# Operand rows for attention scores: picked by 0/1 matrices on TensorE instead of written to and read back from DRAM

## What was changed

Two constant matrices (`pick_q`, `pick_k`) of zeros and ones are made at the start. For each group of four heads, six matmuls of 256 columns (2 pairs of heads, 3 parts) pick and place the rows of the parts in a `work` bank; one instruction (ScalarE for queries, `qr`; VectorE for self keys, `kr`) copies it to `qx` or `kx`, adding the rows of ones. There are 40 such groups for the queries of ten jobs and 16 for the keys of four self jobs. The stores and reads of these rows go, and so do the GpSimd memsets of `qx`. Cross keys still go through DRAM. The sums of `Job(0, 1)` are kept in `phi` and no longer in `quad_out`; the load of the mask, which goes to `phi` too, comes after they are used. The planner's weights change with it (`LATER` 5 to 1), and so the order of all tasks.

```diff
-LATER = 5
+LATER = 1
+def sums_home(j):
+    return "phi" if j.p == CAUSAL or j == Job(0, B - 1) else "quad_out"
...
-    if name == "kstore":
-        return [("pool", 1.0), ("dma", 4.0)] if cross else [("sp", DMA_ISSUE), ("dma", DMA_LATENCY)]
-    if name == "qstore":
-        return [("sp", 3 * DMA_ISSUE), ("dma", DMA_LATENCY)]
-    if name in ("qspread", "kspread"):
-        return [("pool", 3.0), ("dma", 6.0)] if cross and name == "kspread" else [("sp", 2 * DMA_ISSUE), ("dma", DMA_LATENCY)]
+    if name == "kstore":
+        return [("pool", 1.0), ("dma", 4.0)]
+    if name == "kspread":
+        return [("pool", 1.4), ("dma", 12.0)]
+    if name == "qr":
+        return [("pe", 0.75), ("act", 0.62)]
+    if name == "kr":
+        return [("pe", 0.75), ("dve", 0.7)]
...
-        add("qstore", j, after=[("qsplit", j)])
-        add("qspread", j, after=[("qstore", j)])
+        made = [("qsplit", j)]
+        for quad in range(NQUAD):
+            made = [add("qr", j, quad, after=made)]
...
+                elif name in ("qr", "kr"):
+                    quad = task[2]
+                    if name == "qr":
+                        pe.wait_ge(q_split.sem, q_split.at((j, "part2")))
+                        pick, src = pick_q, q_part
+                    else:
+                        pe.wait_ge(k_split[k].sem, k_split[k].at((j, "part2", 0)))
+                        pick, src = pick_k, k_part[k]
+                    for x in range(2):
+                        for c in range(3):
+                            last = nc.tensor.matmul(banks[0][:, SQ * x:SQ * x + SQ], pick[:, 2 * quad + x, c, :, :], src[:, c, :],
+                                                    start=c == 0, stop=c == 2)
+                    last.then_inc(full[0], 1)
...
+                elif name == "qr":
+                    quad = task[2]
+                    ring.wait_ready(act, fill)
+                    if quad == 0 and j.p:
+                        wait_last_use(act, before(j))
+                    elif quad == 0 and j.b == 0:
+                        act.wait_ge(setup_dve, N_SETUP_DVE)
+                    nc.scalar.activation(qx[j.b][:, 2 * quad:2 * quad + 2, :].rearrange("p h n -> p (h n)"), bank[:], ACT.Identity,
+                                         bias=ones_q[:, 0:1]).then_inc(q_rows.sem, 1)
...
+                elif name == "kr":
+                    quad = task[2]
+                    ring.wait_ready(dve, fill)
+                    old = same_kind_before(j)
+                    if quad == 0 and old is not None:
+                        wait_last_use(dve, old)
+                    nc.vector.tensor_scalar(kx[k, b][:, 2 * quad:2 * quad + 2, :].rearrange("p h n -> p (h n)"), bank[:], ones_k[:, 0:1],
+                                            None, ALU.add).then_inc(k_rows.sem, 1)
...
-                if not set_up and name == "mx":
+                if not set_up and name in ("qr", "kr"):
 
                     pe.wait_ge(setup_pool, N_SETUP_POOL)
+                    pe.wait_ge(setup_dve, N_SETUP_DVE)
...
+            for pick in (pick_q, pick_k):
+                step(nc.vector.memset(pick[:].rearrange("q p c a n -> q (p c a n)").bitcast(F32), 0.0))
...
+            by_pair = ident_bf[:].rearrange("q (d p a) -> q p a d", p=NPAIR, a=2)
+            for pick, order in ((pick_q, Q_PART), (pick_k, K_PART)):
+                for r, c in enumerate(order):
+                    at = PART_ROWS + DK * r
+                    step(nc.vector.tensor_copy(pick[:, :, c, :, at:at + DK], by_pair))
...
-                    for a in range(2):
-                        nc.gpsimd.memset(qx[b][HALF * a:HALF * a + 3, :, :].rearrange("p h n -> p (h n)").bitcast(F32), 0.0)\
-                            .then_inc(max_cleared[b].sem, 1)
```

More of the change, by code:

```diff
@@ L24 @@
 AX_X = mybir.AxisListType.X
+XY = mybir.AxisListType.XY
 CORES = 8
@@ L46 @@
 KEYS = {SELF: SQ, CROSS: SK}
[L50 to L53, removed]
+K_PART = [0, 0, 0, 1, 1, 2]
+Q_PART = [2, 0, 1, 0, 1, 0]
+K_BLOCKS = [slice(0, 3), slice(3, 5), slice(5, 6)]
 HEAD_ROWS = DK * len(K_PART)
@@ L163, in stages @@
         return [("sp", 5 * DMA_ISSUE), ("dma", 4.0)]
+    if name == "load_mask":
+        return [("sp", DMA_ISSUE), ("dma", DMA_LATENCY)]
     if name == "load_ctxn":
@@ L274, in takes @@
     if name == "qc" and t[2] == 0:
-        return ["phi" if j.p == CAUSAL else "quad_out"]
+        return [sums_home(j)]
     if name == "tsu0":
@@ L289, in gives @@
     name, j = t[0], t[1]
-    if name == "qstore":
+    if name == "qr" and t[2] == NQUAD - 1:
         return ["q_full"]
-    if name == "kstore" and t[2] == 2:
+    if name == "kr" and t[2] == NQUAD - 1 or name == "kstore" and t[2] == 2:
         return ["k_full%d" % kind(j)]
@@ L347, in prepare_keys @@
             if label == "rest":
-                done_part = [add("kstore", j, 0, after=parts)]
+                done_part = [add("kstore", j, 0, after=parts)] if kind(j) == CROSS else []
             part = []
@@ L352, in prepare_keys @@
             parts = part
-            if label in ("part1", "part2"):
+            if label in ("part1", "part2") and kind(j) == CROSS:
                 done_part = [add("kstore", j, int(label[4]), after=parts + done_part)]
-        add("kspread", j, after=[("kstore", j, 2)] + ([last_scores(old)] if old else []))
+        if kind(j) == CROSS:
+            add("kspread", j, after=[("kstore", j, 2)] + ([last_scores(old)] if old else []))
+        else:
+            made = parts + ([last_scores(old)] if old else [])
+            for quad in range(NQUAD):
+                made = [add("kr", j, quad, after=made)]
         last = last + ([("qc", old, NQUAD - 1)] if old else [])
@@ L371, in make_plan @@
         add("qsplit", j, after=[("qproj", j)])
-        add("qstore", j, after=[("qsplit", j)])
-        add("qspread", j, after=[("qstore", j)])
-        if same_kind_before(j) is None:
-            add("clear", j, after=[("load_x", Job(0, j.b))] + ([("kspread", Job(0, B - 1))] if kind(j) == CROSS else []))
+        made = [("qsplit", j)]
+        for quad in range(NQUAD):
+            made = [add("qr", j, quad, after=made)]
+        if j.p == FIRST_CROSS.p:
+            add("clear", j, after=[("load_x", Job(0, B - 1))])
         if kind(j) == SELF:
@@ L389, in make_plan @@
                 last = add(name, j, after=[last])
-    add("load_soon", Job(0, 0), after=[("kspread", Job(0, 0)), ("load_x", Job(0, B - 1))])
+    add("load_soon", Job(0, 0), after=[("clear", Job(FIRST_CROSS.p, B - 1))])
     waiting[("op", Job(0, 0))].append(("load_soon", Job(0, 0)))
-    add("load_rest", Job(1, B - 1), after=[("qspread", Job(1, B - 1))])
+    add("load_rest", Job(1, B - 1), after=[("kspread", Job(1, B - 1))])
     for t in waiting:
@@ L396, in make_plan @@
             waiting[t].append(("load_rest", Job(1, B - 1)))
-    add("amask", Job(MASKED, 0), after=[("kspread", Job(1, B - 1))])
+    add("amask", Job(MASKED, 0), after=[("kspread", Job(1, B - 1)), ("load_mask", Job(0, B - 1))])
+    add("load_mask", Job(0, B - 1), after=[("load_rest", Job(1, B - 1)), ("tsu1", Job(0, B - 1))])
     for t in waiting:
@@ L427, in ready_time, with rows_made @@
         return max(time, free["pe"]) if engine == "pe" else time
+    def rows_made(j, quad):
+        return [("qr", j, quad)] + ([("kspread", j), ("clear", Job(FIRST_CROSS.p, j.b))] if kind(j) == CROSS else [("kr", j, quad)])
     def more_maxima(k):
-        ok = [j for j in jobs if kind(j) == k and max_left[j] and ("qspread", j) in done and ("kspread", j) in done
-              and all(("clear", x) in done for x in jobs if kind(x) == k and x.b == j.b and same_kind_before(x) is None)]
+        ok = [j for j in jobs if kind(j) == k and max_left[j] and all(x in done for x in rows_made(j, max_left[j][0]))]
         if not ok or len(max_quads[k]) >= 2 and ("mt",) + max_quads[k][-2] not in done:
             return
-        at = {j: max(done[("qspread", j)], done[("kspread", j)], free["pe"]) for j in ok}
+        at = {j: max([free["pe"]] + [done[x] for x in rows_made(j, max_left[j][0])]) for j in ok}
         soonest = min(at.values())
@@ L438, in more_maxima @@
         quad = max_left[j].pop(0)
-        after = [("qspread", j), ("kspread", j)] + [("mt",) + q for q in max_quads[k][-2:-1]]
+        after = rows_made(j, quad) + [("mt",) + q for q in max_quads[k][-2:-1]]
         for pair in (2 * quad, 2 * quad + 1):
@@ L454, in more_scores @@
                 ok = [j for j in ok if kind(j) != k or j in begun]
+        begun = {sums_home(j) for j in jobs if 0 < len(exp_left[j]) < NQUAD}
+        ok = [j for j in ok if len(exp_left[j]) < NQUAD or sums_home(j) not in begun]
         if not ok:
@@ L457, in more_scores @@
         near = [j for j in jobs if kind(j) == SELF and j.p and len(exp_left[j]) == NQUAD and j not in ok
-                and done.get(("qspread", j), 1e9) <= free["pe"] + 2]
```

(91 more changed lines are left out.)

29 lines of the change are left out of this document (15 added, 14 removed).

## What the kernel has to compute

```python
def mha(q_in, kv_in, wq, bq, wk, bk, wv, bv, wo, bo):     # H = 16, dk = 8
    Q, K, V = heads(q_in @ wq + bq), heads(kv_in @ wk + bk), heads(kv_in @ wv + bv)
    scores = jnp.einsum('bhqd,bhkd->bhqk', Q, K) / math.sqrt(dk)
    attn = jnp.einsum('bhqk,bhkd->bhqd', softmax(scores), V)
    return attn @ wo + bo

# p = 0: x = ln(x + mha(x, x));  p = 1: x = ln(x + mha(x, ctx)); x = ln(x + ff(x))
# p = 2: x += causal_mha(ln(x)); p = 3: x += mha(ln(x), ctx);    x += ff(ln(x))
# p = 4: x = ln(x + mha(x, ctx, key mask));  then linear attention on ctx, and ln
```

## Where the time went without the edit

| | before |
|---|---|
| median of 3 runs | 807.39 us |
| the profiled execution, its own time | 807.02 us |
| its span on the slowest core (core 6) | 805.2 us |
| PE (TensorE) busy | 640.3 us, 80% |
| DVE (VectorE) busy | 509.0 us, 63% |
| ACT (ScalarE) busy | 450.7 us, 56% |
| POOL (GpSimd) busy | 178.5 us, 22% |
| chain that ended last, by engine | PE 54%, DVE 16%, DMA 14%, ACT 8% |
| mean granted TensorE clock, core 6 | 0.823 of full speed |

### Profiler output for the unedited kernel

One profiled execution on the slowest core, in us unless ns is written; L12 is line 12 of the kernel. 1 busy time (PEld: TensorE's weight loads), 2 busy tenths in 40 slices (PEclk: granted clock), 3 DMA queues, 4 the chain that ended last, 5 costly groups with the idle time before them and its releaser, 6 DMA issues.

```text
span 805.2 us, 15227 instructions; the slowest of 8 cores (795.5 to 805.2 us)
## 1 busy us (share of the span) xinstructions
PE 640.3 (80%) x5980; PEld 272.0 (34%) x5980; DVE 509.0 (63%) x976; ACT 450.7 (56%) x599; POOL 178.5 (22%) x359
## 2 busy tenths in 40 slices
PE   4768419899997979942799989998999698988982
PEld 2424202333353323330333333443334344332321
DVE  3536109787875755422775778858887577888814
ACT  2264400578774727830035767776687476765680
POOL 3526521014012510020011045107201320000000
PEclk9568555699999859985559999999899899997896
DMA  5749880325073510073040023392208420000000
GB/s 138 189 139 173 185 94 1 106 88 125 2 104 61 160 42 2 2 106 56 0 120 1 8 75 124 51 164 84 80 2 112 80 62 1 2 2 7 1 2 7
DMA packets 35726, 55.50 MB, mean 69 GB/s; under 512 B 2386, under 2 KB 29396, under 8 KB 35526
## 3 DMA queue, kind: packets, MB, share of 16 engines
q0 software_dynamic: 5440, 29.84, 19.9%
q1 hardware_dynamic: 29928, 23.75, 11.9%
q10 hardware_dynamic: 288, 0.95, 0.4%
HBM read 33.17 MB, written 20.54 MB: 67 GB/s over the span
## 4 chain that ended last, share of the span: by engine, by line
PE 54%; DVE 16%; DMA 14%; ACT 8%; issue 5%; SPq 1%; POOL 1%; ACTq 0%; POOLq 0%; DVEq 0%
PE out_bank L1022 19%; PE work L1072 11%; DVE part_max L1340 11%; PE score L1004 9%; DMA q_parts<-q_part 5%; DMA qx<-q_parts 4%; ACT probs L1186 3%; DMA k_parts<-k_part 3%; PE work L1052 2%; PE work L1047 2%; ACT qx L1205 2%; PE work L1086 2%; DMA ctx_n<-in_ctx_dram 1%; PE work L1148 1%; PE work L1141 1%
## 5 line engine op out<-in xcount | busy, mean ns | idle before, releaser
L1340 DVE TENSOR_REDUCE part_max<-work 128x1 f32<-128x512 f32 x576 | 361.9, 682 | 141.9 <-PE work L1072 138.0
L1186 ACT ACTIVATE probs<-score 128x1024 f32<-128x1024 f32 (+1 forms) x344 | 333.8, 1023 | 89.0 <-PE score L1004 82.1
L1072 PE MATMUL work<-kx,qx 54*128 54x512 bf16 (+2 forms) x896 | 210.3, 371 | 77.4 <-DMA qx<-q_parts 45.2
L1022 PE MATMUL out_bank<-probs,vx 128*9 128x256 f32 (+1 forms) x2752 | 202.7, 410 | 11.3 <-ACT probs L1186 6.7
L1004 PE MATMUL score<-qx,kx 54*128 54x256 bf16 (+1 forms) x1376 | 143.0, 297 | 10.3 <-ACT probs L1186 6.4
L1072 PEld LDWEIGHTS work<-kx,qx 54*128 54x128 bf16 x896 | 55.5, 97 | 230.0 <-DVE part_max L1340 76.6
L1022 PEld LDWEIGHTS out_bank<-probs,vx 128*9 128x9 f32 (+1 forms) x2752 | 60.6, 93 | 97.7 <-issue 61.0
L1004 PEld LDWEIGHTS score<-qx,kx 54*128 54x128 bf16 (+1 forms) x1376 | 64.6, 102 | 71.1 <-ACT probs L1186 30.1
L1205 ACT CAST qx<-work 3x512 bf16<-3x512 f32 x80 | 45.8, 573 | 74.5 <-PE work L1100 73.1
L1564 POOL CAST max_part<-neg_max 128x8 bf16<-128x8 f32 x40 | 7.9, 197 | 312.5 <-DVE neg_max L1350 243.4
L1343 DVE TENSOR_REDUCE neg_max<-work 128x2 f32<-128x512 f32 x64 | 42.0, 689 | 46.5 <-PE work L1072 45.1
(11 more groups left out here) (134 smaller groups left out, 518.1 us busy)
## 6 DMA issues: line engine op xcount, KB each, us to landing
kx<-k_parts POOLq DMA_DIRECT2D x12, 1200.8 KB, 17.2
k_parts<-k_part POOLq DMA_DIRECT2D x6, 1200.8 KB, 9.0
k_parts<-k_part POOLq DMA_DIRECT2D x6, 800.5 KB, 7.2
ctx_n<-in_ctxT_dram SPq DMA_DIRECT2D x5, 800.5 KB, 11.2
qx<-q_parts SPq DMA_DIRECT2D x20, 192.0 KB, 3.9
k_parts<-k_part POOLq DMA_DIRECT2D x6, 400.2 KB, 6.5
q_parts<-q_part SPq DMA_DIRECT2D x10, 192.0 KB, 2.4
w_rest<-in_w_rest_dram SPq DMA_DIRECT2D x2, 930.0 KB, 9.2
```

The lines of the kernel that those rows point to most:

```text
L1022: last = nc.tensor.matmul(out_bank[HEAD_SUMS * h4:HEAD_SUMS * h4 + VW, :], vx[k, j.b][0:m, tl, 4 * quad + h4, :], probs[0:m, slot, a, pair ...
L1072: return nc.tensor.matmul(o_, qx[j.b][half, pair, 128 * i:128 * i + 128], kx[k, j.b][half, pair, at:at + n], start=j.p != CAUSAL, stop=sto ...
L1186: nc.scalar.activation(probs[0:m, n % PROB_SLOTS, :, :, :], score[n % 2][0:m], ACT.Exp).then_inc(probs_ready.sem, 1)
L1340: nc.vector.tensor_reduce(part_max[:, slot, h4, i, c:c + 1], s[:], AX_X, ALU.max).then_inc(free, 1)
```

## On the chip

The kernel now needs 3.6% less time.

| | before | after |
|---|---|---|
| median of 4 runs | 807.86 us (802.8 to 810.31) | 777.6 us (775.63 to 781.93) |
| ratio, 95% interval | | 0.9641 [0.9577, 0.9704] |
| profiled execution, its own time | 807.02 us | 775.63 us |
| span, slowest core | 805.2 us (core 6) | 773.8 us (core 0) |
| PE busy | 640.3 us | 645.2 us |

The kernel is 30 us faster, where 778 us was forecast. TensorE does 336 matmuls more and is busy only 5 us longer.

The account below looks back on a forecast made before the run. TensorE bounds most of the span but idles where the change acts. 807 - 41 (waits) - 7 (clock) + 23 (picks) + 3 (start) = 785, less about 7 (home) gives 778 us; 8 chances in 10 between 754 and 800.

Parts of the forecast that it names:

- The waits, 41 us back: TensorE's two waits for queries' rows from DRAM, 45.2 us, go nearly whole; less some 2 us each for picking, about 41.
- The separate home of batch 1's sums gives about 7 us: At the two first self attentions: a separate buffer for batch 1's sums lets them overlap, gaining about 7 us.
- the way to the other side: Batch 0's maxima wait for VectorE or banks, 20 us of waits return, 35 us matmuls on path: 822 us; over 1% slower: 0.07.
- The picks, "35 us of TensorE, 20 to 25 of them on the path": On TensorE: 336 added matmuls at 0.104 us cost 35 us, 20 to 25 on the path, the rest in gaps.
- ScalarE's 40 copies: On ScalarE: 40 added copies of about 0.57 us each, 23 us, mostly hidden.
- Without the idle stretch ahead the clock may stay higher, 5 to 10 us: Stage after the second wait, granted clock 0.70: without idleness ahead it may stay higher, gaining 5 to 10 us.
- The start, 2 to 4 us lost: At the first self attention: it must wait for the pick matrices, so the start may lose 2 to 4 us.

## Afterwards

### Why the prediction was right, and which of its steps were not

The time came out at 777.6 us, forecast 778. The main cause is the one named: the maxima of a job no longer wait for its queries' rows to come back from DRAM. TensorE stood 45.2 us in two such waits before, and not at all after. With only the queries sent through DRAM again, and the order of the changed kernel kept, the kernel took 807.5 us (ratio 1.0002), and 40.3 us of these waits were back. The gain comes only together with a changed weight of the planner, which the prediction left out of its sum, as the second point says.

**The waits, 41 us back: right in mechanism.** The trace of before had shown the queries' rows held up while transfers of 1200.8 KB of batch 1's cross keys were on their way. The Trainium skill, "DMA: Bandwidth & Descriptors", section "Issuing engines are not separate DMA queues", says that transfers started by different engines run on the same 16 DMA engines and interleave. The trace agrees: SyncE started the two small reads within 1.6 us from 92.8 us on, and GpSimd the large ones from 92.9; the first small read took 4.2 us and the second 24.2, where the median of their kind is 3.9. In the second wait it was the stores and not the reads, as the forecast had it: of the three stores of the rows, sent from 346.3 us on beside keys sent at 346.5, the first landed after 2.1 us and the others after 21.7 and 22.1, and the reads behind them took about 4. What the forecast overlooked is that the keys of the first cross stage would come late: they were sent at 59.3 us before and at 72.9 us after, and the maxima began at 96.2 us, when they landed, although the queries of the first four heads were in place at 85.8 (those of the last four at 93.4). Of that first wait some 22 us came back (118.0 to 96.2). For the trips of all ten jobs the runs give an estimate of 49 us, worked out under the sum below, where 41 were forecast.

**"The separate home of batch 1's sums gives about 7 us": wrong.** Without the home the kernel took 780.6 us, ratio 0.9670 against 0.9641 with overlapping intervals, and the same order of tasks. The times alone wouldn't exclude 7 us, but the overlap that was to give them stands without the home: batch 1's first self attention ends at 92.2 us without it and at 92.7 with it. What counts is the planner's weight LATER, 5 before and 1 after; the larger it is, the further back the planner puts that attention. The sum left it out. The four combinations, the picks here all without the home, and with the planner's new assumed durations:

| | LATER = 5 | LATER = 1 |
|---|---|---|
| queries and self keys through DRAM | 807.9 us (1) | 799.9 us (0.9897) |
| picked on TensorE | 816.1 us (1.0093) | 780.6 us (0.9670) |

The weight alone is worth 8 us; the picks alone lose 8; together they gain 27. With the old weight and the early queries, the plan puts the maxima of batch 0's first cross stage ahead of batch 1's first self attention, which then ends at 167.1 us instead of 92.7, and from 104 to 151 us VectorE is busy 45.62 of 47 us, nearly all of it with these maxima. That the weight makes this loss is shown by the run that undid the home alone. The prediction had named an order in which the maxima wait for VectorE as the way to the other side, at 822 us; with the old weight something of that kind came, at 816.1.

**The picks, "35 us of TensorE, 20 to 25 of them on the path": the busy time was too small, the price about right.** The 336 matmuls measure 56.6 us of busy time, in groups of six among other work. Doubling them adds 32.9 us of busy time (0.098 us each, forecast 0.104) and 27 us to the end. So 27 of 33 us reach it, where 20 to 25 of 35 were forecast; the intervals leave 21 to 33, so that the share is larger than forecast is not certain. ScalarE's 40 copies took 27.5 us (forecast 23). What the single set costs with its latency and its copies no run measured by itself.

**"Without the idle stretch ahead the clock may stay higher, 5 to 10 us": wrong in its cause.** With matmuls of constants put into the two waits of the kernel before, TensorE was busy 23.80 of 24 us at full clock through the second (9.5 us of the first stayed idle). The stage of maxima behind the second still had a clock of 0.59 (0.50 before), took about the same time (46 and 45 us), and the kernel 807.2 us. In the changed kernel itself the first cross maxima run at 0.55 right behind 36 us at 0.95. So the clock of such a stage goes with its own work: maxima only, matmuls in pairs that wait for VectorE. The Trainium skill, "TensorE: Matmul & The Clock Gate", has both readings: section "HAM oscillation — how this bites in real kernels" says that a wait for DMA leaves the next work cold, and section "A second HAM failure mode: psum-queue depth-cycling" that short pauses between groups of matmuls, as they go round the PSUM banks, make the clock swing between its two levels by themselves. By the first the filled wait should have come out faster; the run agrees with the second: the clock stood at 0.50 from 382 to 388 us, rose (0.76 from 390 to 394), and was back at 0.51 from 394 to 420. The mean clock did rise, 0.823 to 0.888, and the matmuls of maxima and sums took 28 us less of busy time. That goes with stages in which scores and sums run between the maxima: 0.98 from 375 to 460 us, where the kernel before, at other work, had 0.70. How much of the 30 us it makes was not isolated.

**The start, 2 to 4 us lost: not seen.** The first self attention ends at 68.0 us, before 70.1. The read of the first cross keys was sent 13.6 us later; what that cost was not measured.

**The sum.** Forecast: 41 (waits) + 7 (clock) + 7 (home) gained, 23 (picks) + 3 (start) lost. By the runs: 8 for the weight alone; 27 lost as the price of the doubled picks; and for the queries' DRAM trip in the changed order an estimate of 49 us, from 807.5 - 777.6 = 30 us lost with the trip put back, plus 240 / 336 of the 27 us (19 us) for the query picks that this run left out. 8 + 49 - 27 = 30. The 49 was worked out from the 30 us itself, so the sum tests one thing only: the weight's 8 us equal the price of the self keys' picks, 96 / 336 of 27 us. The terms depend on one another, as the table shows, so this is a check of size and no proof. That the total came out within 1 us is in part luck: the weight that was left out, 8 us, stands in for the home's 7 us, and no run isolates the 7 us put down to the clock.

**What was given back.** The lead of the changed kernel, measured at the projection that ends each attention, stood at 63 us at the seventh attention's end (524.5 to 460.8) and at 32 at the last. At 472 us TensorE, VectorE and GpSimd stopped for 13 us: the load of the masked stage's context, sent at 464.9, took 20.4 us to land, beside cross keys sent at 464.1 (1200.8 KB) and the mask (800.5 KB), and the projection that needs it stood next in TensorE's list. A second new wait of 8.0 us follows between 500 and 600 us. In the kernel before the waits at these two places were 2.6 and 0.6 us. With the queries through DRAM and the order of the changed kernel they were 12.4 and 4.8 us, so they belong to that order. Whether another order of these transfers would save this time was not tried.

### What to carry to other kernels

A small transfer on the critical path can take as long as the large transfers beside it (here 24.2 us instead of 3.9). Where the data is already on chip, moving it with matmuls by a 0/1 matrix can be cheaper, even on the busiest engine: here, by the estimates above, about 19 us for the query picks in place of a trip of about 49 us. Where a planner orders the work by weights, a change of a latency must be tried with the weights anew: here the same change gave 1% slower or 3% faster by one weight. And idle time ahead of a slow stage is no proof that the idleness made it slow: fill it and see.

### What the runs showed of the hardware

TensorE's clock fell to its lower level in a stretch in which it was busy 33.88 of 46 us, right after 24 us at full clock of which it was busy 23.80; pairs of 512-column matmuls that wait for VectorE's reductions of 0.68 us each made that stretch. At a clock of 0.50, in the kernel before, a matmul of the maxima there measured 606 ns (median). In the run with the old weight and the picks it was at 0.50 for 47 us in which it was busy 42.65. Whether a full clock would shorten such a stretch was not tried.

The same count of matmuls showed 56.6 us of busy time as groups of six among other work, and 32.9 us when added within these groups, each set of three right behind its equal: per matmul 0.168 us in the one case and 0.098 us in the other.
